# Two attention layers and their feed-forward stages in one kernel: the chunk stages moved into the attention's queue of side items

### Which function is being tuned?

```python
def _L0_attn_a_ref(x, qkv_w, qkv_b, out_w, out_b):
    qkv = x @ qkv_w.T + qkv_b
    q, k, v = ...
    scores = jnp.einsum('bhid,bhjd->bhij', q, k) / scale
    scores = scores + _alibi_bias(N_HEADS, seq_len, M_SLOPE, x.dtype)[None]
    attn = jax.nn.softmax(scores, axis=-1)
    out = jnp.einsum('bhij,bhjd->bhid', attn, v)
    return out.transpose(0, 2, 1, 3).reshape(batch, seq_len, d_model) @ out_w.T + out_b
...
x = x + _L0_attn_a_ref(_layernorm(x), ...)   # bias, all keys
x = x + _L0_ffn_ref(_layernorm(x), ...)      # W_exp, butterfly, gelu, butterfly, W_con
x = x + _L0_attn_b_ref(_layernorm(x), ...)   # q, k rotated; causal
x = x + _L0_ffn_ref(_layernorm(x), ...)
```

### What was edited?

The phases are gone behind CA. One plan holds all 32 units of both layers in one sequence of steps, and the maxima of one layer run on into those of the next. The chunk stages CB and CC are cut into items of one PSUM bank each (attended, project_out, normed, expand, contract, turn, values) that take their turn in the three side banks, on top of the maxima's pieces, at fixed steps behind the unit that completes the batch: the first chunk of a batch from 3 steps past the middle of its last unit, the second from 3 steps past its end. Work without a bank (norm, store, output) has its place in the queue too. Buffers of the chunks no longer share space with the probabilities; the second layer has its own tile of maxima, and it loads a unit once its batch's queries and keys are stored. The weights of the feed-forward are turned as two items ("widen") at the start of the fourth unit. CA is kept, written apart, with its barrier.

```diff
-        def end_phase(e, n):
-            e.drain().then_inc(phase, 1)
-            e.wait_ge(phase, ENGINES * n)
...
+        def begin(e):
+            e.drain().then_inc(begun, 1)
+            e.wait_ge(begun, ENGINES)
...
+                self.maxima()
+                for layer in range(2):
+                    for b in range(B):
+                        for j in range(NC):
+                            self.chunk(layer, b, j)
+                self.late[self.first[3]] += [("widen", 0), ("widen", 1)]
+                self.count()
...
+            def chunk(self, layer, b, j):
+                u = G * (B * layer + b) + G - 1
+                t = self.first[u] + self.half(u) + 3 if j == 0 else self.first[u + 1] + 3
+                c = (layer, b, j)
+                self.late[t] += [("attended", c)]
+                self.late[t + 1] += [("project_out", c)]
+                self.late[t + 3] += [("norm", c, 0)]
+                self.late[t + 4] += [("normed", c, 0)]
+                self.late[t + 5] += [("expand", c, n) for n in range(HC)]
+                self.late[t + 7] += [("contract", c)]
+                if layer == 1:
+                    self.late[t + 8] += [("output", c)]
+                    return
+                self.late[t + 9] += [("norm", c, 1)]
+                self.late[t + 10] += [("normed", c, 1)]
+                self.late[t + 12] += [("turn", c, 0, 0), ("turn", c, 0, 1)]
+                self.late[t + 14] += [("turn", c, 1, 0), ("turn", c, 1, 1)]
+                self.late[t + 15] += [("store", c, 0)]
+                self.late[t + 16] += [("values", c)]
+                self.late[t + 17] += [("store", c, 1)]
...
+            def wait_used(self, e, *item):
+                k = self.place[item]
+                e.wait_ge(self.side_free[k % MAX_SLOTS], k // MAX_SLOTS + 1)
...
+                    c = item[1]
+                    layer, b, j = c
+                    if kind == "attended":
+                        for g in range(G):
+                            A.wait_used(pe, "out", G * (B * layer + b) + g, j)
+                        mm = turn(bank_, lambda t: O[:, b * KT + j * CT + t, :])
+                    elif kind == "project_out":
+                        A.wait_used(pe, "attended", c)
+                        mm = tiles(bank_, Buffers.ott[j], WOUT[:, layer, :])
+                    elif kind == "normed":
+                        pe.wait_ge(A.xn_ready, A.number["norm", c, item[2]] + 1)
+                        mm = turn(bank_, lambda t: Buffers.xn[j][:, t * P:(t + 1) * P])
+                    elif kind == "expand":
+                        n = item[2]
+                        if n == 0:
+                            A.wait_used(pe, "normed", c, 0)
+                            A.wait_used(pe, "widen", 1)
+                        mm = pe.matmul(bank_, WUP[:, n * P:(n + 1) * P], Buffers.xt[j], start=True, stop=True)
+                    elif kind == "contract":
+                        for n in range(HC):
+                            A.wait_used(pe, "expand", c, n)
+                        for t in range(CT):
+                            for n in range(HC):
+                                mm = pe.matmul(bank_[:, t * P:(t + 1) * P],
+                                               Buffers.gel[j][:, n * CH + t * P:n * CH + (t + 1) * P],
+                                               WDN[:, n, :], start=(n == 0), stop=(n == HC - 1))
+                    elif kind == "turn":
+                        A.wait_used(pe, "normed", c, 1)
+                        mm = pe.matmul(bank_, WB[:, 2 * item[2] + item[3], :], Buffers.xt[j], start=True, stop=True)
+                    elif kind == "values":
+                        mm = tiles(bank_, Buffers.xt[j], WB[:, 4, :])
+                mm.then_inc(A.side_full, 1)
...
+        def attention_act(act):
...
+                else:
+                    layer, b, j = c = item[1]
+                    if kind == "attended":
+                        s = nc.scalar.copy(Buffers.ott[j], bank_)
+                    elif kind == "normed":
+                        s = nc.scalar.copy(Buffers.xt[j], bank_)
+                    elif kind == "expand":
+                        n = item[2]
+                        if n == 0 and (layer, b) != (0, 0):
+                            before = (0, b - 1, j) if layer == 0 else (0, B - 1, j)
+                            act.wait_ge(A.low_done, A.number["turn", before, 1, 1] + 1)
+                        s = nc.scalar.activation(Buffers.gel[j][:, n * CH:(n + 1) * CH], bank_, ACT.Gelu,
+                                                 bias=BUP[:, n:n + 1])
...
+            for t in range(A.total):
+                if t + 1 < A.total:
                     exps(t + 1)
+                for x in A.early[t]:
+                    side(*x)
+                u, qc, _, _ = A.step(t)
+                if t + 1 == A.first[u + 1] or A.step(t + 1)[1] != qc:
+                    act.wait_ge(A.pv_done, t + 1)
                     if u:
+                        act.wait_ge(A.ot_turned, 2 * (u - 1) + qc + 1)
+                    nc.scalar.copy(OT[:, qc, :], PS[:, OT_BANK, :]).then_inc(A.ot_free, 1)
+                for x in A.late[t]:
+                    side(*x)
+            for t in range(A.total, len(A.late) - 1):
+                for x in A.items(t):
+                    side(*x)
...
+            def stats(b, j, n):
+                statistics(dve, b, j, A.stats_done, A.mv_done, A.var_ready, n)
+            def add(c, k, item, biased, n):
+                _, b, j = c
+                if biased is not None:
+                    dve.wait_ge(biased, n + 1)
+                xs = X[:, blocks(b, j), :]
+                nc.vector.tensor_tensor(xs, side_bank(k).rearrange("p (t d) -> p t d", t=CT), xs,
+                                        ALU.add).then_inc(A.side_free[k % MAX_SLOTS], 1)
...
+                elif kind == "project_out":
+                    c = item[1]
+                    add(c, k, item, A.x_biased if c[0] == 0 else None, A.number.get(("attended", c)))
+                    A.wait_used(dve, *item)
+                    stats(*c[1:], A.number[item])
+                elif kind == "contract":
+                    c = item[1]
+                    add(c, k, item, A.ffn_biased, A.fed[c])
+                    if c[0] == 0:
+                        A.wait_used(dve, *item)
+                        stats(*c[1:], A.number[item])
+                else:
+                    c, qk, i = item[1:]
+                    j = c[2]
+                    cols = slice(j * CH, (j + 1) * CH)
+                    dst, table = ((Buffers.turned[j][qk], COS), (ROT[:, :], SIN))[i]
+                    n = A.number["turn", c, qk, 1]
+                    if i == 1 and n:
+                        dve.wait_ge(A.turned, n)
+                    nc.vector.scalar_tensor_tensor(out=dst, in0=bank_, scalar=SCALE if qk == 0 else 1.0,
+                                                   in1=table[:, cols], op0=ALU.mult, op1=ALU.mult).then_inc(free, 1)
+                    if i == 1:
+                        A.wait_used(dve, "turn", c, qk, 0)
+                        A.wait_used(dve, *item)
+                        nc.vector.tensor_tensor(Buffers.q32[j][qk], Buffers.turned[j][qk], ROT[:, :],
+                                                ALU.add).then_inc(A.turned, 1)
+                        dve.wait_ge(A.turned, n + 1)
+                        if c[1]:
+                            dve.wait_ge(A.stored[c[1] - 1], 64)
+                        else:
+                            dve.wait_ge(Begin.stored[j], 32 * B)
+                        nc.vector.tensor_copy(SPL[:, j, qk, 0, :], Buffers.q32[j][qk]).then_inc(A.high_done, 1)
...
+                if 0 <= t < A.total and t + 1 == A.first[A.at[t][0] + 1]:
+                    u = A.at[t][0]
+                    if u + G < len(A.units):
+                        sp.wait_ge(A.exp_done, 2 * (t + 1))
+                        layer, b, _ = A.units[u + G]
+                        if layer:
+                            sp.wait_ge(A.stored[b], 64)
+                        load_unit(sp, u + G)
...
-            attention_pe(pe, AA)
-            end_phase(pe, 2)
-            for n in range(HC):
-                pe.transpose(PS[:, 0, n * P:(n + 1) * P], WDNT[:, n * P:(n + 1) * P], ID[:, :])
-            for n in range(HC):
-                mm = pe.matmul(PS[:, 1, n:n + 1], BEFF[0:1, n * P:(n + 1) * P], ID[0:1, 0:1], start=True, stop=True)
-            mm.then_inc(folded_pe, 1)
-            pe.wait_ge(fold_copied, 3)
-            chunks_pe(pe, CB)
-            end_phase(pe, 3)
-            attention_pe(pe, AB)
-            end_phase(pe, 4)
-            chunks_pe(pe, CC)
+            attention_pe(pe)
```

More of the change, by code:

```diff
@@ L33 @@
 LATENCY = 900
-EARLY = 2
 SCORE_PAIRS = 2
@@ L132, in build, with work @@
         RS = sb("RS", [P, 2, CT])
[L134 to L145, removed]
+        def work(at, n=1):
+            return WORK[:, at * CH:(at + n) * CH]
+        class Buffers:
```

(173 more changed lines are left out.)

798 lines of the change are left out of this document (294 added, 504 removed).

### What does the profiler show before the change?

How to read it: one execution, slowest core, us unless ns; L and a number is a source line. 1 busy time by engine, 2 the same in 40 slices (tenths; PEclk the granted TensorE clock), 3 DMA queues, 4 the chain that set the end, 5 groups by cost and what they waited for, 6 DMA issues and landing times.

```text
span 1793.8 us, 31214 instructions
## 1 busy us (share of the span) xinstructions
PE 1575.4 (88%) x12796; PEld 794.4 (44%) x12796; DVE 1225.6 (68%) x2573; ACT 927.4 (52%) x1136; POOL 248.1 (14%) x282
## 2 busy tenths in 40 slices
PE   3459699999999999999986894859999999999788
PEld 2234244444444444444423562525555555554366
DVE  3329488888888888888802773737777777777133
ACT  1300466666666666666673331035555655556543
POOL 2319983000000000000002441000000000000021
PEclk8655799999999999999997997569999999999999
DMA  8532131000000000000000112100100101000001
GB/s 154 224 102 87 61 97 49 25 22 23 22 23 23 23 24 25 25 26 2 2 2 1 55 64 105 67 21 30 41 33 36 41 29 41 34 27 2 2 18 30
DMA packets 32285, 77.03 MB, mean 43 GB/s; under 512 B 4768, under 2 KB 16304, under 8 KB 27616
## 3 DMA queue, kind: packets, MB, share of 16 engines
q1 hardware_dynamic: 29360, 65.08, 10.6%
q0 software_dynamic: 2784, 9.96, 1.8%
HBM read 55.10 MB, written 20.01 MB: 42 GB/s over the span
## 4 chain that ended last, share of the span: by engine, by line
PE 66%; DVE 14%; SPq 8%; ACT 5%; DMA 4%; issue 2%; POOL 1%; DVEq 0%; ACTq 0%; POOLq 0%
PE PS L801 20%; PE PS L818 18%; PE PS L778 10%; PE PS L760 8%; DVE MX L903 8%; ACT WORK L865 4%; PE PS L324 3%; DMA QA<-MT 3%; PE PS L832 2%; DVE WORK L591 2%; DMA ks<-SPL 1%; SPq L1050 1%; SPq L943 1%; SPq L676 1%; SPq L936 1%
## 5 line engine op out<-in xcount | busy, mean ns | idle before, releaser
L903 DVE TENSOR_REDUCE MX<-PS 128x1 f32<-128x512 f32 (+3 forms) x1792 | 1026.4, 627 | 298.4 <-PE PS L760 184.0
L865 ACT ACTIVATE WORK<-PS 128x1024 f32<-128x1024 f32 (+3 forms) x896 | 786.8, 931 | 510.3 <-PE PS L760 359.2
L818 PE MATMUL PS<-KA,QA 50*128 50x512 f32 (+3 forms) x1792 | 607.8, 478 | 31.1 <-SPq L962 22.2
L818 PEld LDWEIGHTS PS<-KA,QA 50*128 50x128 f32 x1792 | 277.4, 193 | 425.9 <-DVE MX L903 366.8
L801 PE MATMUL PS<-WORK,V 128*9 128x512 f32 (+3 forms) x3584 | 430.4, 552 | 1.0 <-ACT WORK L865 0.9
L778 PE MATMUL PS<-QA,KA 50*128 50x512 f32 (+3 forms) x1792 | 337.8, 417 | 67.0 <-DMA QA<-MT 41.9
L778 PEld LDWEIGHTS PS<-QA,KA 50*128 50x128 f32 x1792 | 169.2, 187 | 141.0 <-ACT WORK L865 80.9
L760 PE MATMUL PS<-MASK,HALVES 64*128 64x128 bf16 x2048 | 188.0, 226 | 0.0
L760 PE MATMUL PS<-DIST,HALVES 64*128 64x128 bf16 x2048 | 168.1, 225 | 0.0
L517 POOL TENSOR_TENSOR RS<-VE,HALF 128x4 f32<-128x4 f32 x32 | 32.5, 1017 | 726.9 <-DVE VE L584 726.9
L985 POOL TENSOR_TENSOR WORK<-WORK 128x256 f32<-128x256 f32 (+1 forms) x156 | 125.6, 833 | 18.1 <-DMA WORK<-in_up_w 8.6
(11 more groups left out here) (73 smaller groups left out, 721.3 us busy)
## 6 DMA issues: line engine op xcount, KB each, us to landing
QA<-qs SPq DMA_DIRECT2D x128, 128.0 KB
KA<-ks SPq DMA_DIRECT2D x64, 256.0 KB
qs<-SPL SPq DMA_DIRECT2D x16, 512.0 KB, 2.7
ks<-SPL SPq DMA_DIRECT2D x16, 512.0 KB, 2.8
WORK<-in_up_w POOLq DMA_DIRECT2D x9, 512.0 KB, 8.9
WORK<-in_down_w POOLq DMA_DIRECT2D x9, 512.0 KB, 4.3
X<-in_x SPq DMA_DIRECT2D x4, 512.0 KB, 7.2
QA<-MT SPq DMA_DIRECT2D x128, 8.0 KB, 1.8
```

Of the source, the lines that this page charges most:

```text
L818: mm = pe.matmul(bank_[:, 0:width], QA[rows, g, pair, qt * P:(qt + 1) * P], KA[rows, g, pair, half * CH:half * CH + width], start=True, st ...
L865: nc.scalar.activation(PR[:, t % 2, 2 * pair:2 * pair + 2, lo:CH], score_banks(n)[:, :, lo:CH], ACT.Exp).then_inc(a.exp_done, 1)
L903: nc.vector.tensor_reduce(to, bank_[:, 0:width], AX_X, ALU.max).then_inc(a.side_free, 1)
```

### What were the times without the change?

| what | before |
|---|---|
| time, median of 3 runs | 1795.57 us (1794.9 to 1801.07) |
| the profiled execution | 1795.79 us, span 1793.8 us |
| TensorE busy | 1575.4 us (88%) |
| VectorE busy | 1225.6 us (68%) |
| ScalarE busy | 927.4 us (52%) |
| GpSimd busy | 248.1 us (14%) |
| mean granted clock of TensorE | 0.92 |

### Did it help?

The edit saved 2.4% of the run time.

The changed kernel takes 1753.7 us (median of 4 runs, 1748.86 to 1758.5) against 1796.75 us for the kernel before on the same chip: ratio 0.9758, 95% interval 0.9729 to 0.9787, so 43 us or 2.4% faster. The profiled execution has a span of 1750.2 us (before 1793.8).

A forecast was written before the change was run, and what follows sets the result against it. TensorE was taken to bound both attentions, not the stretch between. 88 us of idle time plus about 20 from the clock, 108, less 40 of stalls and 12 of table changes, net about 56: 1739 us, range 1700 to 1785.

The forecast's parts named there:

- the main step: Between the two attentions TensorE is not the bound; what it leaves idle there can be won.
- Term 1: Boundary between the attentions: TensorE's idle 7.3, 20.6 and 51.8 us can be won, and about 20 through the clock.
- Term 2: Start of the kernel, before the first attention: the prediction has no gain or cost for it.
- Term 3: Last stage: of 18.0 us idle 8 won, bare end some 20 us; stalls 1 us per chunk outside layer 0.
- The terms for VectorE and for the tables: Beside attention: stalls of 4 us per layer-0 chunk, 1 for others, 40 us; table changes 41 us, about 12 showing.
- The way to the slower side: In the attentions all table changes and nearly all VectorE bursts (112 us) hold up exponentials and scores: about 1800 us.

### Why the change gave 43 us, and what of the forecast held

The forecast was 1739 us, 56 us faster, in a range of 1700 to 1785; measured were 1753.7 us, 43 us faster. Direction and range held, and the main step did: between the two attentions TensorE was not the bound, and the change wins the time that it waited there. Three terms of the sum were off, and they partly cancelled. A unit in what follows is one batch by four heads; units 0 to 15 are the attention of layer 0, units 16 to 31 that of layer 1. A chunk is half a batch's rows in one of the stages that were moved.

**The main cause is the handoff between the layers: stores, loads and the first maxima of layer 1, once one behind the other.** From the first exponential of the last layer-0 unit to the first of layer 1 it was 278.3 us before and 43.9 us after, while the eight chunks that had stood there added 149 us to the steps of the attentions (114.0 for the first six, 35.0 for the last two). The net is 85.4 us. In the kernel before the 278.3 us divide into 39.8 for the unit, 136.0 for the stage of chunks and 102.5 for the handoff (columns: stretch, its us, busy us of TensorE, weight load, VectorE, ScalarE, GpSimd with instructions, granted clock, DMA share, GB/s):

```profile
909.20:949.00 39.80, 34.07 (x266) 10.33 (x264) 1.38 (x6) 32.13 (x35) 0.00 (x0) 1.00 0.00 1
949.00:1085.00 136.00, 115.43 (x587) 74.76 (x588) 82.67 (x263) 44.33 (x71) 50.93 (x44) 0.92 0.13 48
1085.00:1187.50 102.50, 48.92 (x208) 30.35 (x206) 45.19 (x99) 3.07 (x5) 6.16 (x5) 0.56 0.19 72
```

The last chunk's matmuls run on to 1100.5 us, beside the first loads of the handoff. So the chunks cost 149 us beside the attention and 136 to 151 as a stage: they gained about nothing by being moved. The handoff gave the 85 us, or 98 at most (102.5, less the 4.1 by which the last unit grew). With nothing but the loads and the first maxima of layer 1 held back to the end of layer 0 the changed kernel took 1826.2 us, 72.5 us longer and slower than the kernel before; in that stretch the trace showed 107.7 us instead of 43.9, with a load of 22.0 us and a transfer of 14.0 us bare in the chain. So 64 us of the handoff are shown by a run. The remaining 21 of the 85 are read from the chain of the kernel before and were not run alone: there the last stores stood bare as well (issued from 1107.6 us, then 16.7 us until they had landed), and the transfer of the maxima took longer:

```profile
1107.64 0.67 SPq L676
1108.35 5.83 SPq L676
1114.23 3.96 SPq L676
...
1163.64 20.95 DMA QA<-MT
```

**Term 1: what TensorE had to do there, forecast too large.** The forecast took the busy time of TensorE in the boundary as work that would all come back: 41.7 us for the last unit of layer 0 and about 27 us (47.3 us at a granted clock of 0.57) for the first maxima of layer 1. Both readings were too high. The 41.7 us were those of 900 to 949 us, and the unit starts at 909.2; its own are 34.1. The 47.3 us held some 11 us of matmuls of the last chunks. Measured were 43.9 us for the unit with 51 of the 68 pieces of maxima, and 0.3 us more for the unit before it, which took the others: 4.4 us for the maxima instead of 27. The unit without maxima had largely been paced by ScalarE's exponentials (they are 47% of its chain of waits), so TensorE had room: 394 matmuls instead of 266 (the pieces, and the first ones of a chunk) made it 4.1 us longer and TensorE's busy time 9.7 us longer. That is the larger part of why layer 0's part won 85 us where the forecast's own terms give about 62. The Trainium skill says, on the page "Perfetto Trace Analysis", section "Identifying the Most-Contended Engine", that matmul busy time is not a good measure of how close a kernel is to its limit, because pipelined matmuls look smaller in a trace. The rows here fit that: busy time and length of the unit grew by different amounts.

**Term 2: the start, not forecast at all.** The forecast gave the first stage no cost. In the changed program the queue engine joins the barrier behind the first stage only after it has issued the loads of four units; the weight fold, TensorE's first work behind that barrier, waited 65.6 us for it (21.9 us before), and the first exponential came at 219.1 us instead of 194.3. The program before signed first and loaded two units ahead of the last stores. With the signature alone put first the first exponential came at 204.4 us, with both at 195.4 us, and the times were 1728.3 and 1731.6 us, or 0.9635 and 0.9597 of the kernel before beside each, against 0.9758 for the changed kernel. So these 24 us are a slip in the rewritten start and no property of the new schedule.

**Term 3: layer 1's part, forecast as a loss of some 6 us, measured a loss of 17 us.** The forecast had 8 us of idle time to win there, 8 us of stalls and about 6 us of table changes against it. Units 19 to 31 got 80.4 us longer and the end behind the last exponential 63.4 us shorter. Those 80.4 us are six chunks; the last two finish in the end, which took 37.0 us instead of the stage's 100.4. At the upper clock a chunk costs 11.4 us beside the attention (units 19 and 20 together 87.2 us against 64.3 without chunks) and as a stage of their own the eight cost 12.6 us each, with TensorE busy 80.3 of the 100.4 us, so little could be won. Two things turned little into a loss. The bare end was estimated at 20 us and took 37.0, because both chunks of the last batch finish there one behind the other. The chain of the changed kernel shows the expansion and the contraction twice, with a single gelu of 0.70 us between them, the first time for the first chunk and then for the second:

```profile
1716.82 5.38 PE PS L659 x8
...
1723.06 3.81 PE PS L665 x32
...
1735.76 6.37 PE PS L659 x8
...
1742.98 3.82 PE PS L665 x32
```

And in batches 1 and 2 the granted clock fell for a while: unit 24 took 56.9 us in the changed kernel against 52.0 in an execution where the clock stayed at its upper level. The clock is most of the miss: with the queue engine's signature put first, units 19 to 31 took 478.1 us instead of 488.7, with hardly a spell in them, and the end 36.1, so that layer 1's part lost only 5.5 us, near the forecast's 6. With layer 1's chunks put back as a stage behind the attention the kernel took 1744.5 us, 9 us less.

**The terms for VectorE and for the tables held in their sum.** Stalls were put at 4 us a layer-0 chunk over the 14.4 us of TensorE, and table changes at under 1 us a chunk, 19.2 us together; six chunks took 114.0 us, 19.0 each. How much of the 4.6 us over TensorE's own is VectorE's was not measured apart. Of the 37 us of table loads (29 of 1.28 us; 32 were forecast) about 8 showed: at equal clock a pair of chunks got 0.7 to 1.3 us shorter when the gelu was replaced by the identity. The way to the slower side that the forecast named, all table changes and nearly all bursts bare, did not come. It was also added up too low: 41 and 112 us against 108 won give up to about 1840 us, not 1800. VectorE's burst is visible as a wait, but a small one; the only idle stretch of TensorE over 1 us between 1398 and 1412 us stands behind a chunk's statistics (start, us, engine and line, [idle before]):

```profile
1408.06 0.50 PE L617 MATMUL PS<-KA,QA 50*128 50x512 f32 x1 [1.02 <-DVE MXB L793]
```

The sum, by the forecast's terms against the traces: layer 0 won 85 us instead of about 62, layer 1 lost 17 instead of some 6, the start lost 25 instead of none. That the gain came within 13 us of the forecast rests on errors that cancel, not on a sum that was right.

### What carries over to other kernels?

A boundary between two stages is worth what its handoff costs in sequence (stores, loads, first items, their transfers), and work of a full engine gains nothing by being moved beside other work of the same engine: take the first, and keep for the second the form with the shorter tail. When phases are rewritten, compare for each engine what it has issued when it signs a barrier; here one engine that signed behind its DMA issues held the weight fold for 65.6 us. In a unit that another engine paces there is more room on TensorE than its busy time says: 128 more matmuls made such a unit 4.1 us longer. And cut a trace at events, not at round times, before busy time is counted as a unit's work.

### What did the runs show of the hardware?

- The granted clock alone moved identical work. Spells at 0.50 (1.2 GHz) of about 13.6 us each came in the same two units (24 and 28) in three executions: the changed kernel, the one with the handoff put back, and the one with the barrier first and two units loaded early. In the changed kernel they stood at 1410.0 to 1423.6 us and 1567.0 to 1580.7 us, with TensorE busy 8.48 of the 9.50 us right before the first and all of the time in it. Unit 24 took 56.9 us with a spell and 52.0 without:

```profile
1400.50:1410.00 9.50, 8.48 (x98) 5.03 (x97) 7.59 (x23) 3.84 (x7) 1.02 (x1) 1.00 0.02 5
1410.00:1423.60 13.60, 13.60 (x65) 6.70 (x65) 5.85 (x13) 6.59 (x9) 1.27 (x1) 0.50 0.12 46
```

  What starts them is open. Times of one kernel spread with the clock: with the barrier first, runs took 1722.7 us at a mean clock of 0.947 and 1746.9 us at 0.932.
- A change of ScalarE's function table took the load and nothing else. The timeline of the changed kernel has the last gelu until 1426.10 us, the load, and the exponential 0.02 us behind it:

```profile
1425.41 0.69 ACT L722 ACTIVATE WORK<-PS,BUP 128x512 f32<-128x512 f32 x1 [0.17 <-PE PS L659]
1426.11 1.28 ACT L700 ACT_TABLE_LOAD   x1
1427.41 1.08 ACT L700 ACTIVATE WORK<-PS 128x512 f32<-128x512 f32 x2
```

  The Trainium skill, page "ScalarE: Activation LUTs", section "What ACT_TABLE_LOAD costs", puts a change at 1283 ns for the load and about 1380 ns for a drain. The load agrees (1.28 us); the drain is not in this trace, where no load starts over 0.02 us behind the work before it except the very first, and the measurement decides.
- The transfer of the maxima, in pieces of 8 KB whose median over the kernel is 1.8 us from issue to landing, took 26.6, 22.8 and 14.0 us in the chains where unit loads had been issued ahead of it.
